# Bias rows of 65 instead of 33, one maximum for two query tiles, and z from mean and deviation, in a FiLM-conditioned linear attention layer

**Trace summary.** The page is one execution under the profiler, slowest core; times in us unless marked ns, Lnnn a source line. Parts: engine busy times, 40 slices in busy tenths (PEclk is TensorE's granted clock), DMA queues, the critical chain, the costliest instruction groups (busy, mean ns, idle before and its releaser), DMA issues.

```text
span 110.7 us, 2906 instructions
## 1 busy us (share of the span) xinstructions
PE 94.3 (85%) x1015; PEld 73.6 (66%) x1015; DVE 86.4 (78%) x219; ACT 65.0 (59%) x224; POOL 70.7 (64%) x128
## 2 busy tenths in 40 slices
PE   0069999999999996999999999999999979629760
PEld 0014967996795695669866976698669657529550
DVE  5566987468688699779987997699569766979990
ACT  5065464668269646785587558664958696243520
POOL 4080478828745977796869587958095759984500
PEclk9999999999999999999999999999999999976999
DMA  2888956300000000020011002000200000002025
GB/s 57 273 257 262 342 192 191 99 0 3 3 0 6 3 0 6 25 70 0 6 48 46 0 0 84 17 6 6 95 0 0 6 0 0 6 0 95 0 95 189
DMA packets 6497, 6.89 MB, mean 62 GB/s; under 512 B 452, under 2 KB 5940, under 8 KB 6484
## 3 DMA queue, kind: packets, MB, share of 16 engines
q1 hardware_dynamic: 6308, 6.57, 18.6%
q10 hardware_dynamic: 176, 0.14, 0.5%
HBM read 4.61 MB, written 2.10 MB: 61 GB/s over the span
## 4 chain that ended last, share of the span: by engine, by line
DVE 31%; PE 30%; POOL 17%; issue 10%; ACT 6%; DMA 3%; POOLq 0%; DVEq 0%
PE ps_qv L930 13%; DVE bn L592 5%; DVE h L712 4%; POOL rstd L340 3%; DVE y L733 3%; DMA x_all<-x 3%; POOL z L353 3%; PE ps_qv L929 3%; ACT yn L507 2%; DVE k_max L668 2%; POOL h_lo L393 2%; PE ps_yo L1042 2%; POOL x_all L400 2%; PE ps_yo L986 2%; ACT k_exp L518 2%
## 5 line engine op out<-in xcount | busy, mean ns | idle before, releaser
L518 ACT ACTIVATE k_exp<-ps_k,k_max 128x64 f32<-128x64 f32 x64 | 19.0, 320 | 3.3 <-DVE k_max L668 3.3
L655 DVE TENSOR_REDUCE q_max<-ps_qv 128x16 f32<-128x256 f32 x16 | 6.8, 425 | 10.9 <-PE ps_qv L930 10.9
L930 PE MATMUL ps_qv<-w_hi,z_lo 128*128 128x512 f32 x32 | 14.3, 447 | 0.0
L518 ACT ACTIVATION_READ_ACCUMULATOR k_exp<-ps_k,k_max 128x1 f32 x64 | 13.7, 214 | 0.0
L930 PE MATMUL ps_qv<-w_hi,z_hi 128*128 128x512 f32 x32 | 13.6, 424 | 0.0
L930 PE MATMUL ps_qv<-w_lo,z_hi 128*128 128x512 f32 x32 | 12.6, 393 | 0.0
L340 POOL TENSOR_TENSOR rstd<-var_e,power 128x2 f32<-128x2 f32 x16 | 11.4, 712 | 1.3
L507 ACT ACTIVATE yn<-y,shift,rstd 128x256 f32<-128x256 f32 x14 | 7.7, 599 | 7.8 <-POOL shift L345 7.8
L393 POOL TENSOR_TENSOR h_lo<-h,h_hi 128x512 fp32r<-128x512 f32 x6 | 7.7, 1283 | 6.5 <-ACT h_hi L536 6.5
L400 POOL TENSOR_TENSOR x_all<-x_all,o_bias 128x512 f32<-128x512 f32 x8 | 10.7, 1345 | 0.0
L499 ACT ACTIVATE qk_t<-ps_t 128x512 f32<-128x512 f32 x16 | 8.7, 593 | 3.4 <-PE ps_t L967 3.3
(11 more groups left out here) (145 smaller groups left out, 271.6 us busy)
## 6 DMA issues: line engine op xcount, KB each, us to landing
x_all<-x SPq DMA_DIRECT2D x8, 256.0 KB, 3.3
out<-x_all SPq DMA_DIRECT2D x8, 256.0 KB, 2.1
film_raw<-L_cond_film_emb_W SPq DMA_DIRECT2D x1, 1024.0 KB, 6.5
w_raw<-L_cond_Wk SPq DMA_DIRECT2D x1, 256.0 KB, 3.6
w_raw<-L_cond_Wq SPq DMA_DIRECT2D x1, 256.0 KB, 3.1
w_raw<-L_cond_Wv SPq DMA_DIRECT2D x1, 256.0 KB, 3.7
w_raw<-L_cond_film_out_W SPq DMA_DIRECT2D x1, 256.0 KB, 6.7
const<-consts ACTq DMA_DIRECT2D x1, 130.0 KB, 3.1
```

Of the source, the lines that this page charges most:

```text
L518: last = nc.scalar.activation(k_exp[u.side][:, k, b * T:(b + 1) * T], ps_k[:, n * T:(n + 1) * T], ACT.Exp, bias=k_max[u.side][:, n:n + 1], ...
L655: nc.vector.tensor_reduce(q_max[u.side][:, j], q_of(j), X, ALU.max).then_inc(qmax_done, 1)
L930: last = nc.tensor.matmul(ps_qv[:, j], a[u.side][:, k, t], w[:, k, 0:2 * D], start=k == 0 and n == 0, stop=end)
```

**Timings so far.**

| | before |
|---|---|
| median of 3 runs (lowest to highest) | 112.41 us (112.32 to 112.84) |
| the profiled execution's own time | 112.54 us |
| span of its trace | 110.7 us |
| TensorE busy | 94.3 us (85%) |
| VectorE busy | 86.4 us (78%) |
| GpSimd busy | 70.7 us (64%) |
| ScalarE busy | 65.0 us (59%) |

**Computes.**

```python
xn = layernorm(x) * norm_scale + norm_bias
q, k, v = xn @ Wq + bq, xn @ Wk + bk, xn @ Wv + bv
k = where(mask == 1, -inf, k);  v = where(mask == 1, 0, v)
q = softmax(q, over the 16 channels of a head);  k = softmax(k, over the tokens)
attn = einsum('bhse,bhsd->bhed', k, v);  y = einsum('bhtd,bhed->bhte', q, attn)
scale, shift = split(silu(cond) @ film_emb_W + film_emb_b)
h = layernorm(y) * film_norm_scale + film_norm_bias
h = h * (1 + scale) + shift
out = x + silu(h) @ film_out_W + film_out_b
```

**Patch.**

`b_rows` and `one_rows` get 65 rows, the new ones zero; GpSimd sets `b_rows`' query half to zero at the start. The maximum and the subtraction of the query softmax become one instruction each for both tiles, at the place where those of tile 1 stood; ScalarE's copy of `v` of tile 0 follows the exponential. GpSimd computes z as (x - mean) * rstd, without the negated rstd and the shift. For y the negated mean is computed ahead of the deviation, and the shift is its product with rstd. The order of the rest is kept.

```diff
-        b_rows = sb("b_rows", [ROWS, 2 * D], F32R)
-        one_rows = sb("one_rows", [ROWS, P], F32R)
+        WIDE = 65
+        b_rows = sb("b_rows", [WIDE, 2 * D], F32R)
+        one_rows = sb("one_rows", [WIDE, P], F32R)
...
-            pool.wait_ge(s_zeros, 2)
+            nc.gpsimd.memset(b_rows[:, 0:D].bitcast(F32), 0.0).then_inc(s_zeros, 1)
+            pool.wait_ge(s_zeros, 3)
...
+            def reciprocal_deviation(u, stats, mv_t, var, var_done, scale, scale_done, used):
...
-                wait(pool, scale_done, u.times(1, 1))
-                nc.gpsimd.tensor_scalar(negative[u.side][:], scale[u.side][:], -1.0, None,
-                                        ALU.mult).then_inc(negative_done, 1)
-                wait(pool, negative_done, u.times(1, 1))
-                nc.gpsimd.tensor_tensor(offset[u.side][:], mv_t[u.side][:, :, 0], negative[u.side][:],
-                                        ALU.mult).then_inc(offset_done, 1)
 
             def z_of(u):
-                scale_and_shift(u, stats_x, mv, var_e, var_x, rstd, rstd_x, neg_rstd, neg_x, shift, shift_x, z_done)
-                wait(pool, shift_x, u.times(1, 1))
+                reciprocal_deviation(u, stats_x, mv, var_e, var_x, rstd, rstd_x, z_done)
+                wait(pool, rstd_x, u.times(1, 1))
                 wait(pool, zt_full, u.times(1, -1))
                 for j in range(TILES):
-                    last = nc.gpsimd.tensor_scalar(z[u.side][:, j], x_tile(u, j), rstd[u.side][:, j:j + 1],
-                                                   shift[u.side][:, j:j + 1], ALU.mult, ALU.add)
+                    last = nc.gpsimd.tensor_scalar(z[u.side][:, j], x_tile(u, j), mv[u.side][:, j, 0:1],
+                                                   rstd[u.side][:, j:j + 1], ALU.subtract, ALU.mult)
                 last.then_inc(z_done, 1)
 
             pool.wait_ge(s_power, 1)
...
-                scale_and_shift(u, stats_y, mv2, var_e2, var_y, rstd2, rstd_y, neg_rstd2, neg_y, shift2, shift_y,
-                                yn_done)
+                wait(pool, stats_y, u.times(1, 1))
+                wait(pool, shift_y, u.times(1, -1))
+                nc.gpsimd.tensor_scalar(neg_mean[u.side][:], mv2[u.side][:, :, 0], -1.0, None,
+                                        ALU.mult).then_inc(neg_y, 1)
+                reciprocal_deviation(u, stats_y, mv2, var_e2, var_y, rstd2, rstd_y, yn_done)
+                wait(pool, neg_y, u.times(1, 1))
+                wait(pool, rstd_y, u.times(1, 1))
+                nc.gpsimd.tensor_tensor(shift2[u.side][:], neg_mean[u.side][:], rstd2[u.side][:],
+                                        ALU.mult).then_inc(shift_y, 1)
...
-                wait(act, qsub_done, u.times(TILES, j + 1))
+                wait(act, qsub_done, u.times(1, 1))
...
-                v_of(s, 0)
                 of(s.back(2), silu_tanh)
                 q_exponential(s)
+                v_of(s, 0)
                 v_of(s, 1)
...
-                mean_variance(u, bn, bn_done, mv, shift_x, stats_x)
+                mean_variance(u, bn, bn_done, mv, z_done, stats_x)
...
+            dve.wait_ge(s_zeros, 3)
+            nc.vector.tensor_copy(b_rows[0:ROWS, kb], b_full[:, kb])
...
+            def q_of():
+                return ps_qv[:, :, 0:D].rearrange("p j (h c) -> p j h c", c=HEAD)
+
+            def maximum(u):
+
+                wait(dve, qv_full, u.times(TILES, TILES))
+                nc.vector.tensor_reduce(q_max[u.side][:], q_of(), X, ALU.max).then_inc(qmax_done, 1)
+
+            def less_maximum(u):
+                wait(dve, qmax_done, u.times(1, 1))
                 wait(dve, qexp_done, u.times(1, -1))
-                nc.vector.tensor_tensor(q_sub[u.side][:, j].rearrange("p (h c) -> p h c", c=HEAD), q_of(j),
-                                        q_max[u.side][:, j, :, None].to_broadcast([P, H, HEAD]),
+                nc.vector.tensor_tensor(q_sub[u.side][:].rearrange("p j (h c) -> p j h c", c=HEAD), q_of(),
+                                        q_max[u.side][:, :, :, None].to_broadcast([P, TILES, H, HEAD]),
                                         ALU.subtract).then_inc(qsub_done, 1)
 
             def k_maximum(u):
...
                 of(h, film_factor)
                 a_masked(a)
                 k_reciprocal(s)
-                maximum(s, 1)
-                less_maximum(s, 1)
+                maximum(s)
+                less_maximum(s)
...
+                maximum(last_unit)
                 k_reciprocal(last_unit)
-                less_maximum(last_unit, 1)
+                less_maximum(last_unit)
...
-                wait(pe, qsub_done, u.times(TILES, j + 1 - TILES))
+                wait(pe, qsub_done, u.times(1, 0))
```

More of the change, by code:

```diff
@@ L164, in build @@
         var_e = two("var_e", [P, TILES])
-        neg_rstd = two("neg_rstd", [P, TILES])
         rstd = two("rstd", [P, TILES])
-        shift = two("shift", [P, TILES])
         z = two("z", [P, TILES, D])
@@ L187, in build @@
         var_e2 = two("var_e2", [P, TILES])
-        neg_rstd2 = two("neg_rstd2", [P, TILES])
+        neg_mean = two("neg_mean", [P, TILES])
         rstd2 = two("rstd2", [P, TILES])
@@ L221, in build @@
         stored = sem("stored")
-        bn_done, stats_x, var_x, rstd_x, neg_x, shift_x, z_done = map(
-            sem, ["bn_done", "stats_x", "var_x", "rstd_x", "neg_x", "shift_x", "z_done"])
+        bn_done, stats_x, var_x, rstd_x, z_done = map(sem, ["bn_done", "stats_x", "var_x", "rstd_x", "z_done"])
         zt_full, zhi_done, zlo_done = map(sem, ["zt_full", "zhi_done", "zlo_done"])
@@ L330, in _ @@
             nc.gpsimd.memset(kt_rows[64:65, :].bitcast(F32), 1.0).then_inc(s_ones, 1)
-            def scale_and_shift(u, stats, mv_t, var, var_done, scale, scale_done, negative, negative_done,
-                                offset, offset_done, used):
+            def reciprocal_deviation(u, stats, mv_t, var, var_done, scale, scale_done, used):
                 wait(pool, stats, u.times(1, 1))
@@ L527, in q_exponential @@
             def q_exponential(u):
-                wait(act, qsub_done, u.times(TILES, TILES))
+                wait(act, qsub_done, u.times(1, 1))
                 wait(act, t_full, u.times(TILES, -TILES))
@@ L641, in _ @@
             dve.wait_ge(s_bfull, 1)
-            nc.vector.tensor_copy(b_rows[:, kb], b_full[:, kb])
+            dve.wait_ge(s_zeros, 3)
+            nc.vector.tensor_copy(b_rows[0:ROWS, kb], b_full[:, kb])
             nc.vector.tensor_copy(kt_rows[0:1, :], b_full[0:1, kb]).then_inc(s_bfull, 1)
@@ L785, in step @@
                     residual(s.back(3), ps_yo[:, :, 0:D])
-                maximum(s, 0)
-                less_maximum(s, 0)
                 of(h, film_factor)
@@ L810, in head @@
                 dve.wait_ge(s_bq, 1)
-                nc.vector.tensor_copy(b_rows[:, 0:D], b_full[:, 0:D]).then_inc(s_bhi, 1)
+                nc.vector.tensor_copy(b_rows[0:ROWS, 0:D], b_full[:, 0:D]).then_inc(s_bhi, 1)
                 x_stats(second)
@@ L821, in head @@
                                                ALU.mult).then_inc(s_csilu, 1)
-                maximum(first, 0)
-                less_maximum(first, 0)
                 x_stats(first.back(-2))
@@ L826, in head @@
                 x_mean(first.back(-2))
-                maximum(first, 1)
-                less_maximum(first, 1)
+                maximum(first)
+                less_maximum(first)
                 z_low(second)
@@ L841, in tail @@
                 k_maximum(last_unit)
-                maximum(last_unit, 0)
-                less_maximum(last_unit, 0)
-                maximum(last_unit, 1)
+                maximum(last_unit)
                 k_reciprocal(last_unit)
-                less_maximum(last_unit, 1)
+                less_maximum(last_unit)
                 a_masked(penult)
@@ L1112, in tail @@
                 y_products(penult)
-                wait(pe, qsub_done, last_unit.times(TILES, TILES))
+                wait(pe, qsub_done, last_unit.times(1, 1))
                 a_blocks(last_unit, ps_qv)
```

**Outcome.** Slower: a run takes 2.3% more time than it did.

The change made the kernel slower. Four runs of the changed kernel took 115.34 us in the median (114.58 to 116.37) against 112.5 us before; the ratio is 1.0226, with a 95% interval of 1.0137 to 1.0315. A later measurement gave 114.66 us (114.19 to 116.43) against 112.64, a ratio of 1.0165 (1.0086 to 1.0244). In each of the two, one run (116.37 and 116.43 us) counts as slow; it is in the median but not in the ratio.

The account below looks back on a forecast made before the run. It took a ring through tile 1, VectorE, GpSimd, ScalarE and TensorE to bound each steady step. Loop +0.9, easing -0.3, head -1.3 and tail -0.16 summed to -0.9 us, so 111.5 us, range 110.3 to 112.7.

Parts of the forecast that it names:

- The head: Start of the kernel: z starting 0.72 us earlier and two bias gaps worth 0.58 us, together 1.3 us gained.
- the 0.58 us forecast: In the head, where TensorE alone paces 15 to 28 us: two more bias gaps that count, 0.58 us gained.
- The ring: Steady step from query-value tile 1 round to the next: +0.52 merge, -0.29 bias, -0.08 y shift, net +0.15 us, six times +0.9.
- GpSimd's earlier work may ease SiLU's product a little.: In the loop: earlier GpSimd work shortens VectorE's SiLU product, 0.3 us gained in all.
- Bias rows: TensorE's bias products: 65 rows remove the idle time before the 33-row load, 0.29 us gained per product.
- The strongest way to the other side: Loop loses 0.15 us per step without easing, weights and bias rows swallow z's head gain: 112.7 us; slower had chance 0.17.

**Why the prediction was wrong.**

It forecast 111.5 us, in a range of 110.3 to 112.7, and gave 0.6 to faster; the kernel took 115.34 us, and 114.66 in a second measurement.

- **The main cause: the new z.** The forecast let z start 0.72 us earlier in the head, because the negation and the shift ahead of it fall away, counted on earlier work of GpSimd in the loop, and carried z's own duration over unchanged. That is the step that failed: the price of z was a term put at nothing, without a row for a subtraction. On GpSimd, subtract and multiply over 256 columns took 1,247 ns on average, multiply and add 566. With two per unit, z took 2.4 to 2.5 us instead of 1.1, so a unit lost about 0.7 us net. With multiply and add put back in z alone, the changed kernel took 112.25 us, a ratio to before of 0.9992 (0.9959 to 1.0024), against 1.0165 (1.0086 to 1.0244) and 1.0226 with the subtraction. A kernel with four pairs of operations on the same operands gave 558 ns for multiply-add and add-multiply and about 1,240 for subtract-add and multiply-subtract: the subtraction decides.
- **Where the loss arises.** Not evenly. Told by the start of the query maximum, the changed kernel is 1.27 us behind the one with z put back at the second unit, 2.60 us two units later, and 3.18 at the seventh of the eight units. The head and the first steps make most of it, the steady steps 0.58 us.
- **The head.** The forecast had 1.3 us gained there. z began earlier (6.35 us) and ended later, at 8.83 us instead of 8.36. At the query maximum of the second unit the kernel with z put back is 1.13 us ahead of the kernel before (27.60 against 28.73 us), and the changed kernel 0.14 behind (28.87). So the head's gain from the bias rows is real, larger than the 0.58 us forecast, and the subtraction spent it.
- **The ring.** The forecast let a step run from tile 1 through VectorE's maximum, SiLU's product, y and its statistics, the normalised y and TensorE, and charged the merge 0.52 us there, of which the bias rows gave 0.29 back. That ring did not set the step. With the merge alone the steps took 10.84 to 10.86 us, against 10.78 to 10.90 before, and the kernel was slower by 0.58% (0.24 to 0.92). The forecast had the part from SiLU's product to y's statistics right and the way back wrong: VectorE goes on to the key maximum and the statistics of x (4.13 to 4.24 us from the end of SiLU's product to GpSimd's first instruction for z, in every profile), GpSimd makes the deviation, z, the FiLM addition and the key softmax and starts its addition of the output bias to `x_all` (4.81 us, and 5.54 with the subtraction), and SiLU's product ends about 1.85 us after that start. The three parts give 10.8 to 10.9 us, as measured. No data pass from the addition to SiLU's product; the two only hold each other up. The chain of waits of the kernel before does not show this last link: it leaves the addition through 1.25 us in which no wait is shown. There GpSimd waits for the rounded SiLU product, and that wait does not set the step.
- **"GpSimd's earlier work may ease SiLU's product a little."** That the two collide was right: the product takes 0.68 us alone and up to 1.83 next to the addition. But the 0.3 us did not come. Where the addition started first, the product ended about 0.55 us after it, so with z put back the steps stayed at 10.80 to 10.88 us. The product was eased where GpSimd came later, not earlier.
- **Why the same z cost so differently.** In the kernel before it, alone, cost 0.8 us by the medians (113.4 against 112.58), which is not clear of noise; with merge and wide rows 2.4 (114.66 against 112.25); with the merge and rows of 33 4.2 (117.3 against 113.09, two kernels that differ in the y shift too). All three lost 1.0 to 1.5 us up to the second unit and 2.1 to 2.6 up to the fourth. Behind that the order of the two instructions decides. A late z delays GpSimd's addition, so that SiLU's product can start ahead of it; the product then ends 0.58 us after the addition's start instead of about 1.85. With z alone changed this brought steps of 10.26 to 10.62 us and 1.2 us back. The merge holds the product back by 0.5 us and takes that away: with merge and 33 rows the addition led in every step, and the steps took 11.19 to 11.60 us.
- **Bias rows.** The gap was sized rightly: 0.28 us per product (0.29 forecast). The Trainium skill (TensorEngine Tiling (Array Packing), Key Properties) says that a change of the tiling mode drains TensorE; the trace agrees in so far as 0.36 us of idle time before the 33-row load are gone with 65 rows. That the 33 rows are such a change of mode is not shown. As long as z was the old one, the wide rows, with the new y shift, gained 1.0 us up to the second unit, 1.36 up to the third and next to nothing in the later steps. With the subtraction and the merge in place, going back to 33 rows cost 2.6 us (117.3 against 114.66); 0.9 us of it stood there by the fourth unit, and 0.94 arose in the one step in which SiLU's product then started behind the addition instead of ahead of it.
- **The strongest way to the other side** that was named, 0.15 us lost per loop step and the head's gain from z swallowed by the weights, did not come about: the head's gain was lost to z itself, a price that no term of the sum contained.

What stays open: the profiles of the changed kernel differ by the clock (one execution had half-clock stretches in the loop and in the tail, and a span longer by 1.5 us, nearly all of it in the tail), and how often that happens was not measured beyond eight executions. Why GpSimd takes twice as long for a subtraction is not shown. Nor is what the other parts of the change are worth: with z put back the span is 0.75 us shorter than before in the median (110.05 against 110.8), the time only 0.3, because more of it lies outside the span. Whether z as an addition of the negated mean would pay in the whole kernel was not timed as such; the kernel with four pairs, where half of the units have that price, took 111.2 us in its one run.

**What to carry to other kernels.**

An instruction that does the same arithmetic in fewer steps is not cheaper until one like it has been timed on that engine: on GpSimd a subtraction in the pair doubled the time, and an addition did not. When two engines' instructions take longer side by side than alone, look at which one starts first, and find the ring through both of them before sizing anything; time added ahead of the one that waits was free here, and time that made the leading one second was paid. A chain of waits shows no link where two instructions only hold each other up. A distance that stays the same in every kernel, while its neighbours change, shows what the ring consists of.

**What the runs showed of the hardware.**

- GpSimd's tensor-scalar instruction on 128 x 256 f32 took 556 to 560 ns in the median with multiply and add in either order, and 1,228 to 1,242 ns with a subtraction in either place.
- VectorE's product of two operands in SBUF and GpSimd's addition of two operands in SBUF went one after the other. When GpSimd was first in the steady steps, it took its usual 1.29 us and VectorE ended about 0.55 us later; when VectorE was ahead by 0.27 us, it took 0.85 us and GpSimd 1.73. The Trainium skill (GPSIMD Engine Reference, Specifications) says that GpSimd shares its SBUF interfaces with VectorE and contends with VectorE instructions that have two inputs in SBUF; the traces agree, and they show that the one that starts first goes first.
- Which of the two led was worth 1.26 us per step: VectorE's product ended 1.84 us after the addition's start when the addition led by 0.01 us, and 0.58 us after it when the product led by 0.27.
- A product of 33 rows between products of 128 rows took 0.63 us from the start of the product ahead to the start of the one behind; padded with zeros to 65 rows it took 0.35 us.
